# A transformer layer with ternary weights: raw weight pieces loaded once instead of twice

**Trace summary.** How to read it: one execution, slowest core, us unless ns; L and a number is a source line. 1 busy time by engine, 2 the same in 40 slices (tenths; PEclk the granted TensorE clock), 3 DMA queues, 4 the chain that set the end, 5 groups by cost and what they waited for, 6 DMA issues and landing times.

```text
span 1329.5 us, 28424 instructions
## 1 busy us (share of the span) xinstructions
PE 1295.6 (97%) x9996; PEld 914.3 (69%) x9996; DVE 940.9 (71%) x2421; ACT 796.2 (60%) x1468; POOL 708.0 (53%) x959
## 2 busy tenths in 40 slices
PE   9888999999999999999999999999999999999997
PEld 6566766767677676777677676777667777666775
DVE  6776988776778767886778767787778767634333
ACT  3787887666666665657566566656656566533332
POOL 3355698645555556555456456555465463425432
PEclk9998999999999999999999999999999999999999
DMA  7897848866577586875678666885758646610000
GB/s 231 265 285 231 245 139 204 195 132 130 126 174 172 108 161 144 158 150 122 141 149 171 137 124 139 174 158 119 150 119 171 135 98 122 126 36 25 25 17 32
DMA packets 397276, 190.75 MB, mean 143 GB/s; under 512 B 318800, under 2 KB 372432, under 8 KB 397136
## 3 DMA queue, kind: packets, MB, share of 16 engines
q1 hardware_dynamic: 396272, 187.37, 62.8%
q10 hardware_dynamic: 864, 1.57, 0.4%
HBM read 84.48 MB, written 25.17 MB: 82 GB/s over the span
## 4 chain that ended last, share of the span: by engine, by line
PE 86%; DVE 4%; DMA 4%; issue 2%; POOL 2%; ACT 2%; SPq 1%; POOLq 0%; DVEq 0%; ACTq 0%
PE J L1631 28%; PE Y L1649 16%; PE J L1568 13%; PE J L1578 8%; PE J L1559 7%; PE S L1631 5%; PE O L1543 4%; PE S L1511 3%; DMA spill<-split 2%; PE Y L1519 1%; DMA W<-in_w_qkv 1%; DVE swp L1227 0%; DVE prob L1290 0%; POOL swp L859 0%; PE S L1507 0%
## 5 line engine op out<-in xcount | busy, mean ns | idle before, releaser
L1649 PE MATMUL Y<-down_q,room 128*128 128x512 fp8e4 x1024 | 262.3, 379 | 0.6 <-DVE room L1358 0.6
L1568 PE MATMUL J<-xnT,W 128*128 128x512 f32 x512 | 243.8, 602 | 1.3 <-ACT xnT L1002 1.2
L1043 ACT ACTIVATE prob<-prob,peak 128x256 f32<-128x256 f32 x512 | 229.8, 498 | 20.6 <-DVE peak L1290 20.2
L1290 DVE CUSTOM_DVE_ANT_0 prob<-S,band,neg_score_scale 128x256 f32<-128x256 f32 x512 | 225.5, 478 | 9.7 <-PE S L1508 3.2
L1631 PE MATMUL J<-xT,gate_q 128*128 128x256 f16 x1760 | 211.7, 274 | 5.1 <-DVE room L1344 5.1
L1631 PE MATMUL J<-xT,up_q 128*128 128x256 f16 x1776 | 212.0, 273 | 0.0
L1631 PEld LDWEIGHTS J<-xT,gate_q 128*128 128x128 fp8e4 x1760 | 172.0, 98 | 51.1 <-DVE room L1344 9.6
L1096 ACT ACTIVATE room<-J,sig_scale 128x512 f32<-128x512 f32 x111 | 76.2, 687 | 214.7 <-PE J L1631 214.7
L1631 PEld LDWEIGHTS J<-xT,up_q 128*128 128x128 fp8e4 x1776 | 173.4, 98 | 43.7 <-DVE room L1352 1.6
L1344 DVE SCALAR_TENSOR_TENSOR room<-room,J 128x512 f32<-128x512 f32 x111 | 76.2, 687 | 174.3 <-ACT room L1096 174.2
L893 POOL TENSOR_TENSOR o_n<-o_raw,rinv 128x128 f32<-128x128 f32 x128 | 53.1, 415 | 269.3 <-DVE rinv L1319 269.2
(11 more groups left out here) (159 smaller groups left out, 2029.7 us busy)
## 6 DMA issues: line engine op xcount, KB each, us to landing
spill<-split SPq DMA_DIRECT2D x64, 256.0 KB, 2.5
Qp<-spill SPq DMA_DIRECT2D x127, 128.0 KB, 2.9
Kp<-spill SPq DMA_DIRECT2D x125, 128.0 KB, 3.0
x_in<-in_x SPq DMA_DIRECT2D x32, 256.0 KB, 3.7
X<-in_x SPq DMA_DIRECT2D x32, 256.0 KB, 3.9
out_x<-X SPq DMA_DIRECT2D x32, 256.0 KB, 3.4
Kc<-Kp SPq DMA_DIRECT2D x32, 128.0 KB, 3.0
room<-in_w_gate SPq DMA_DIRECT2D x8, 512.0 KB, 6.8
```

Source lines behind the costliest of these rows:

```text
L1043: e = nc.scalar.activation(prob[:, prob_home(U), a, :], prob[:, prob_home(U), a, :], ACT.Exp, bias=peak[:, prob_home(U), a:a + 1], scale=-1.0)
L1290: e = nc.vector.tensor_tensor_reduce(out=prob[:, prob_home(U), a, :], in0=S_ps[U % 2][:, a * 2 * P:(a + 1) * 2 * P], in1=mask[:], scale=ne ...
L1568: e = pe.matmul(dst[:], W[:, part, c, g * P:(g + 1) * P], xnT[:, c, :], start=(c == 0), stop=(c == DC - 1))
L1649: e = pe.matmul(Y_ps[t][:], h[:, q % HELD, part, (a * HT + t) * P:(a * HT + t + 1) * P], down_q[:, 2 * pair + a, :], start=(pair == 0 and ...
```

**Timings so far.**

| what | value |
|---|---|
| time, median of 3 | 1329.83 us (1327.91 to 1330.48) |
| profiled execution | 1331.63 us, span 1329.5 us |
| TensorE (PE) busy | 1295.6 us, 97% |
| VectorE, ScalarE, GpSimd busy | 71%, 60%, 53% |
| mean granted TensorE clock | 0.992 |
| DMA | 190.75 MB, mean 143 GB/s |
| read from HBM | 84.48 MB |
| chain that ended last | PE 86%, DVE 4%, DMA 4%, issue 2%, POOL 2%, ACT 2% |

**Reference program.**

```python
x = x + layernorm(attention(layernorm(x)))      # 16 heads of 32, rotary, causal window of 128
x = x + layernorm(ffn(layernorm(x)))

def ternary_quant(w):
    scale = mean(abs(w)) + 1e-8
    return clip(round(w / scale), -1, 1) * scale

def ffn(x):                                      # W_up, W_gate: 2048 x 512, W_down: 512 x 2048
    return (silu(x @ wu.T) * (x @ wg.T)) @ wd.T  # wu, wg, wd = ternary_quant(...)
```

**Change tried.** Each raw piece is loaded once. It stays in one of nine places (the five of before and the four of `room`) from its load until it has been cut; the absolute sum no longer overwrites it, its element output goes to `xs`, which nothing reads at that time. Sums, loads and cuts have new slots: the first matrix is cut in slots 9 to 24 (before: 9 to 36), the second in 33 to 46 (37 to 52), the third in 53 to 68 as before. The second and third mean are formed in slots 32 and 52 (21 and 36). Signs come two slots behind their rounding. The first users of `room` and `xs` in the feed-forward stage wait for the last cut or sum there. The ones ahead of the first score are 12 instead of 24.

```diff
+SUM_AT = [-2, -1, 0, 1, 2, 4, 5, 6,
+          8, 17, 19, 21, 23, 25, 27, 30,
+          35, 39, 41, 43, 45, 46, 48, 50]
+LOAD_AT = [-1, -1, -1, -1, -1, -1, -1, 3,
+           5, 14, 16, 18, 20, 22, 24, 27,
+           29, 36, 38, 40, 42, 43, 45, 47]
+HOME = [7, 8, 3, 2, 1, 4, 0, 5,
+        6, 7, 8, 3, 2, 1, 4, 0,
+        5, 6, 7, 8, 3, 2, 1, 4]
...
-WARM_UP = [14, 0, 4, 2, 3, 24]
+WARM_UP = [14, 0, 4, 2, 3, 12]
...
-SUM_SLOTS = {8: 0, 21: 1, 36: 2}
+SUM_SLOTS = {8: 0, 32: 1, 52: 2}
...
         def cut_slot(c):
 
-            if c < CUT_SLOWLY:
-                return CUT_FIRST + 2 * c + (1 if c >= CUT_SLOWLY - 2 else 0)
-            return CUT_FIRST + CUT_SLOWLY + c
+            n, k = divmod(c, CHUNKS)
+            return 33 + 7 * k // 8 if n == 1 else (9, 0, 53)[n] + k
...
+        def load_raw(engine, m):
 
             n, k = divmod(m, PIECES)
-            at_least(engine, abs_done, m - 3)
-            where = sum_raw[:, m % 4, :]
+            before = [p for p in range(m) if HOME[p] == HOME[m]]
+            if before:
+                engine.wait_ge(cut_done, 2 * (before[-1] + 1))
+            where = raw[HOME[m]]
...
-            engine.dma_start(where, weights(n, k * PIECE)).then_inc(sum_loaded[m % 4], 16)
+            engine.dma_start(where, weights(n, k * PIECE)).then_inc(raw_loaded[HOME[m]], 16)
...
-            def load_for_cut(m):
-                n, k = divmod(m, PIECES)
-                earlier = [k for k in range(m) if cut_home(k) == cut_home(m)]
-                if earlier:
-                    sp.wait_ge(cut_done, 2 * (earlier[-1] + 1))
...
-                sp.dma_start(where, weights(n, k * PIECE)).then_inc(cut_loaded[cut_home(m)], 16)
...
             def absolute_sum(m):
 
-                act.wait_ge(sum_loaded[m % 4], 16 * (m // 4 + 1))
-                piece = sum_raw[:, m % 4, :]
-                nc.scalar.activation(piece, piece, ACT.Abs,
+                act.wait_ge(raw_loaded[HOME[m]], 16 * turn_at_home(m))
+                at_least(act, abs_done, m)
+                nc.scalar.activation(unread, raw[HOME[m]], ACT.Abs,
...
             def gate_curve(q):
 
                 act.wait_ge(up_done, q + 1)
+                if q < 2:
+                    act.wait_ge(cut_done, 2 * (last_at_home(5) + 1))
```

More of the change, by code:

```diff
@@ L61 @@
 PIECES = D * F // P // PIECE
-AHEAD = 4
-CUT_FIRST = 9
-CUT_SLOWLY = 12
+SUM_AT = [-2, -1, 0, 1, 2, 4, 5, 6,
[7 more added lines that the diff above has]
+        5, 6, 7, 8, 3, 2, 1, 4]
 EARLY = 56
@@ L356, in layer @@
         h = room[:, 4 * CHUNK:].bitcast(F16).rearrange("p (b s n) -> p b s n", b=HELD, s=2)
-        sum_raw = room[:].rearrange("p (b n) -> p b n", b=4)
         y2 = sb("y2", [P, HT, D])
         ones = xf[:, 0:P]
-        cut_raw = [parts[:].bitcast(F32).rearrange("p b s k -> p (b s k)"), y2[:].rearrange("p t d -> p (t d)"),
-                                       xT[:, 1].bitcast(F32).rearrange("p t c q -> p (t c q)"),
-                    X1[:, TT:TT + 2].rearrange("p t d -> p (t d)"), X1[:, TT + 2:].rearrange("p t d -> p (t d)")]
+        raw = [parts[:].bitcast(F32).rearrange("p b s k -> p (b s k)"), y2[:].rearrange("p t d -> p (t d)"),
+               xT[:, 1].bitcast(F32).rearrange("p t c q -> p (t c q)"),
+               X1[:, TT:TT + 2].rearrange("p t d -> p (t d)"), X1[:, TT + 2:].rearrange("p t d -> p (t d)")
+               ] + [room[:, b * PIECE:(b + 1) * PIECE] for b in range(4)]
+        unread = xs[:].rearrange("p s k -> p (s k)")
         st_z, mv_z = sb("st_z", [P, HT, 6]), sb("mv_z", [P, HT, 2])
@@ L395, in layer @@
         ff_turned = sems("ff_turned", HT)
-        sum_loaded, cut_loaded = sems("sum_loaded", 4), sems("cut_loaded", 5)
+        raw_loaded = sems("raw_loaded", 9)
         stored = sems("stored", 2 * TT)
@@ L507, in ff_emptied, with turn_at_home, last_at_home @@
                 at_least(engine, hid_done, n + 1)
[L509 to L518, removed]
         def sums_at(s):
-            return [m for m in range(3 * PIECES) if sum_slot(m) == s]
+            return [m for m in range(3 * PIECES) if SUM_AT[m] == s]
         def cut_slot(c):
-            if c < CUT_SLOWLY:
-                return CUT_FIRST + 2 * c + (1 if c >= CUT_SLOWLY - 2 else 0)
-            return CUT_FIRST + CUT_SLOWLY + c
+            n, k = divmod(c, CHUNKS)
+            return 33 + 7 * k // 8 if n == 1 else (9, 0, 53)[n] + k
         def cut_chunks_at(s):
             return [c for c in range(3 * CHUNKS) if cut_slot(c) == s]
-        def sign_slot(c):
-            return cut_slot(c) + (3 if c < 2 * CHUNKS else 2)
         def signs_at(s):
[L536 to L549, removed]
+            return [c for c in range(3 * CHUNKS) if cut_slot(c) + 2 == s]
+        def turn_at_home(m):
+            return sum(HOME[k] == HOME[m] for k in range(m + 1))
+        def last_at_home(home):
+            return max(m for m in range(3 * PIECES) if HOME[m] == home)
         def weights(n, begin):
@@ L559, in weights @@
             return rows[:, first:first + PIECE // cols, :]
-        def load_for_sum(engine, m):
+        def load_raw(engine, m):
             n, k = divmod(m, PIECES)
-            at_least(engine, abs_done, m - 3)
-            where = sum_raw[:, m % 4, :]
+            before = [p for p in range(m) if HOME[p] == HOME[m]]
+            if before:
+                engine.wait_ge(cut_done, 2 * (before[-1] + 1))
+            where = raw[HOME[m]]
             if n == 2:
                 where = where.rearrange("p (c n) -> p c n", n=D)
-            engine.dma_start(where, weights(n, k * PIECE)).then_inc(sum_loaded[m % 4], 16)
+            engine.dma_start(where, weights(n, k * PIECE)).then_inc(raw_loaded[HOME[m]], 16)
         def pack_q_row(engine, row, g):
@@ L580, in cut_chunk @@
         def cut_chunk(c):
-            return cut_raw[cut_home(c // 2)][:, c % 2 * CHUNK:(c % 2 + 1) * CHUNK]
+            return raw[HOME[c // 2]][:, c % 2 * CHUNK:(c % 2 + 1) * CHUNK]
         block = ctx.enter_context(nc.Block())
@@ L596, in load_x1 @@
                 if tile == 1:
-                    homed = [m for m in range(3 * PIECES) if cut_home(m) == 3 + t // 2]
-                    sp.wait_ge(cut_done, 2 * (homed[-1] + 1))
+                    sp.wait_ge(cut_done, 2 * (last_at_home(3 + t // 2) + 1))
                 at_least(sp, stored[k], 16 * (tile // 2))
@@ L605, in store @@
                 sp.dma_start(out_rows[:, n, :], X1[:, k, :]).then_inc(stored[k], 16)
-            def load_for_cut(m):
-                n, k = divmod(m, PIECES)
-                earlier = [k for k in range(m) if cut_home(k) == cut_home(m)]
-                if earlier:
-                    sp.wait_ge(cut_done, 2 * (earlier[-1] + 1))
-                where = cut_raw[cut_home(m)]
-                if n == 2:
-                    where = where.rearrange("p (c n) -> p c n", n=D)
-                sp.dma_start(where, weights(n, k * PIECE)).then_inc(cut_loaded[cut_home(m)], 16)
             def turn_hidden_input(n):
@@ L622, in turn_hidden_input @@
                 if half == 1:
-                    homed = [m for m in range(3 * PIECES) if cut_home(m) == 2]
-                    sp.wait_ge(cut_done, 2 * (homed[-1] + 1))
+                    sp.wait_ge(cut_done, 2 * (last_at_home(2) + 1))
                 sp.dma_start_transpose(out=xT[:, half % 2, t], in_=xs[:].rearrange("p s k -> p (s k)")
@@ L718, in _ @@
             sp.wait_ge(k_packed, 64)
-            for m in range(AHEAD // 2, AHEAD):
-                load_for_sum(sp, m)
+            for m in (2, 3):
+                load_raw(sp, m)
             spill_q(0, 1)
-            load_for_sum(sp, AHEAD)
+            load_raw(sp, 4)
             for t in range(TT):
                 load_x(1, t)
-            load_for_sum(sp, AHEAD + 1)
+            load_raw(sp, 5)
             spill_k(0, 1)
+            load_raw(sp, 6)
             pack_q(0, 1)
@@ L739, in _ @@
                             turn_hidden_input(half * HT + t)
-                for m in range(AHEAD, 3 * PIECES):
-                    if s == load_slot(m):
-                        load_for_sum(sp, m)
+                for m in range(3 * PIECES):
+                    if s == LOAD_AT[m]:
+                        load_raw(sp, m)
                 for move, g, ahead in first[u] if i == 0 and u in first else later[u] if i >= 2 and u in later else moves.get(u, ()):
@@ L751, in _ @@
                     load_tables(i + 1)
-                for m in range(3 * PIECES):
-                    if s == cut_load_slot(m):
-                        load_for_cut(m)
                 first_load = 22 if i else 27
@@ L916, in to_whole @@
                 n, m = c // CHUNKS, c // 2
-                pool.wait_ge(cut_loaded[cut_home(m)], 16 * cut_turn(m))
+                pool.wait_ge(raw_loaded[HOME[m]], 16 * turn_at_home(m))
                 pool.wait_ge(inverses, n + 1)
@@ L1087, in ff_high @@
                 act.wait_ge(xf_done, n + 1)
+                act.wait_ge(abs_done, 3 * PIECES)
                 if n:
@@ L1100, in hidden_high @@
```

(8 more changed lines are left out.)

**After the run.** The kernel needs nearly the same time, 0.48% less.

The kernel after takes 1321.74 us (median of 5, 1319.43 to 1322.62) against 1329.33 us (median of 5, 1327.91 to 1330.48): a ratio of 0.9952, 95% interval 0.9939 to 0.9964, or 6.4 us less by the ratio and 7.6 us by the medians.

What follows compares the result with a forecast made beforehand. TensorE is busy nearly all the time once the feed-forward stage runs, so only the first 240 us can win or lose. 1329.8 - 7 - 1 + 1 = 1322.8, about 1322.5 us, range 1313 to 1330 us.

Steps and rivals of the forecast that it cites:

- a lighter load on the DMA engines in the first 240 us: First 240 us: removing 24 loads of 512 KB, 12.6 MB, saves an estimated 39 us of transfer time at 326 GB/s.
- four stretches: 74 to 80, 104 to 110, 110 to 116, 220 to 230 us: 14.3 us of idle time and clock, half counted, 7 us.
- the ones: Ahead of the first score: 12 fewer save 3.3 us of TensorE, mostly turned into a later wait; 1 us counted.
- the late third mean: Slot 52, just ahead of the first hidden input and the third matrix's first rounding: costs 1 us.
- The price of the clock: In the slow stretches: granted clock of 0.72, 0.57 and 0.84 costs about 1.68, 2.58 and 1.60 us more.
- The stretch at 74 to 80 us: Q and K round trips, DMA engines full: TensorE idle 2.04 us, clock about 1.68 us more; half counted as gain.
- The stretch at 104 to 116 us: TensorE idle 2.62 us in 104 to 110 and 1.80 in 110 to 116, clock about 2.58 us more; half counted.
- the wait for the rotary table: On the chain of waits in the first 240 us: the sine table load took 3.82 us.
- The stretch at 220 to 230 us: Start of the feed-forward stage: TensorE idle 1.93 us, clock about 1.60 us more; half counted as gain.
- The long spill: Q and K round trips: one spill on the chain of waits took 9.24 us, against a median of 2.5 us.

**Why the forecast time came out right, and which of its steps did not.**

**Main cause: the bytes of the second loads.** The prediction held that the gain comes from a lighter load on the DMA engines in the first 240 us. With only the bytes of the second loads taken from the kernel before (16 KB each instead of 512 KB, all slots and waits kept) it took 1323.88 us against 1329.9 us, ratio 0.9961: 5.2 of the 6.4 us, and the rest is within the intervals. With as many bytes read again in the kernel after, as 24 copies of 512 KB from DRAM to DRAM that nobody waits for, it took 1332.39 us against 1328.62 us for before, and the gain was gone; these copies also write 12.6 MB, so its excess over before is no measure of the loads. With both loads kept and only the new slots and 12 ones taken it took 1331.16 us, ratio 1.0018. So it is shown that fewer bytes are enough for most of the 0.48%, and that the new slots without them bring nothing in sum. At one place, the rotary table below, the new slots did as much as the whole change.

**The sum came out right, 1322.5 forecast and 1321.74 measured, although its parts did not; that is partly luck.** It counted half of the idle and slow time of four stretches, 7 us, plus 1 us for the ones, less 1 us for the late third mean. In the traces one stretch kept nothing, one gave nearly all it had, the ones gave nothing and the late mean cost nothing, so that errors to both sides cancel in part. The traces also differ by 10.4 us where the runs differ by 6.4 us by the ratio, so the sizes below are those of one execution each. The price of the clock was too high as well: it was taken over each whole stretch, idle time included. TensorE was busy 3.96, 4.20 and 8.07 us in the three slow ones, at 0.72, 0.57 and 0.84, so over the busy time alone it is, as an estimate, 3.96 x 0.28 + 4.20 x 0.43 + 8.07 x 0.16 = 4.2 us instead of 5.9.

**The stretch at 74 to 80 us brought nothing.** The prediction counted its 3.7 us of idle time and clock like the others, as DMA load on the Q and K round trips. What held it was GpSimd, which stood waiting for the first of the second loads, with the rotation (`swp`) queued behind it. Before:

```profile
68.22 0.69 POOL L919 TENSOR_SCALAR parts<-parts,inv_mean 128x512 f32<-128x512 f32 x1 [3.43 <-DMA parts<-in_w_up]
70.84 1.27 POOL L859 TENSOR_TENSOR swp<-swp,sinT 128x512 f32<-128x512 f32 x1
```

and after, with the piece already in place:

```profile
65.12 0.69 POOL L894 TENSOR_SCALAR room<-room,inv_mean 128x512 f32<-128x512 f32 x1
```

That wait went with the second load, and slot 19 came 3.1 us earlier. With the second loads cut to 16 KB but kept, the wait stayed (3.98 us; slot 15 at 80.57 us, before 80.69). But the gain was lost three slots later to a limit that the prediction did not look at. ScalarE is busy 19.80 of 20 us between 80 and 100 us (before 19.64), it has made 11 signs by then instead of 5, and TensorE waits 2.02 us for its copy of the transposed input. From slot 21 to 22 the kernel after takes 7.5 us, before 4.1 us. That ScalarE is this limit is read from the chain; no run changed it alone. The chain of after there:

```profile
88.24 0.72 ACT up_q L1114
88.96 0.80 ACT prob L1018 x2
89.76 1.15 ACT xnT L977 x2
90.91 0.48 ACT turned L1027
91.39 0.38 ACT xs L1106
```

**The stretch at 104 to 116 us brought nearly all it had, 6.0 us of 7.0.** Here the wait for the rotary table was named, but too low: the chain's 3.82 us for the sine table leaves out the 3.52 us behind it called "issue", in which VectorE still waited for the table (6.4 and 7.7 us from issue to landing for cosine and sine). It is the largest term, and halving it was wrong. It went altogether because the tables are issued 8.6 us earlier, at 88.7 instead of 97.3 us. The earlier issue is mostly the work of the slots and not of the bytes: with the second loads cut to 16 KB in the kernel before, the tables were still issued at 97.2 us, landed 1.6 and 2.5 us sooner, and gave 3.6 us of the 6.0. With both loads whole and only the new slots, they were issued at 90.9 us, VectorE did not wait, and the stretch gave all 6.0 us; that kernel lost them again by slot 50, 8.3 us behind after, where GpSimd waited 7.92 us for a second load.

**The stretch at 220 to 230 us brought 2.7 us of its 3.5, and 1.4 us more came ahead of it.** The transposing transfer that took 5.04 us on the chain before is off it after. With the second loads cut to 16 KB it is off the chain too, and the start of this stage gave the same 2.7 us. With the last 8 of the 24 copies put back into the kernel after, the first `down` matmul came 1.7 us later, and the kernel took 1322.82 us.

**The ones brought 0, not 1 us.** The prediction took the 12 ones fewer for 3.3 us of TensorE, the length of their records, and let 1 us of it through. The records overlap, and each multiplication of ones is two matmuls in the trace. Before, and after:

```profile
29.61 5.52 PE L1597 MATMUL O<-xf 128*128 128x128 f32 x48
29.46 2.84 PE L1579 MATMUL O<-xf 128*128 128x128 f32 x24
```

So 2.7 us were saved, 0.85 us of them turned into a wait for the packed K, and the first score came 1.8 us earlier. By slot 8 nothing was left: it starts at 59.63 us, and with the 24 ones put back at 59.48 us, in a kernel of 1320.89 us. The wait for the next packed Q and K was 3.07 us with 12 ones and 2.83 us with 24, and the clock between 36 and 58 us was 0.86 and 0.92.

**The late third mean cost nothing, where 1 us was counted.** Slots 50 to 53 took 9.17 us before and 9.28 after.

**The long spill was not the second loads' doing, and cost little by itself.** The prediction led with the spill of 9.24 us. With the second loads cut to 16 KB it still took 9.05 us, and the kernel had most of its gain. With both loads whole and the new slots the packing behind it was issued after 6.0 us, and there was no gain. With 9 copies of 512 KB put back in slots 2 to 13 of the kernel after, it took 9.96 us again, but the kernel lost only 1.9 us (1324.16 us). It costs as far as it delays what stands behind it in SyncE's queue, above all the table load. All 24 copies cost 9.6 us; how much of that belongs to the 7 in slots 15 to 34 alone stays open.

**What to carry to other kernels.**

A redundant load costs what stands behind it: find the transfer that someone waits for, here a table of 256 KB, and count the bytes and the waits ahead of it in its queue. Fewer bytes make it land sooner, other slots make it issue sooner; try them apart, as here either helped the same stretch, but only fewer bytes the whole kernel. Read "issue" ahead of an instruction together with the landing time of its operand before calling it free of a cause. A gain in one slot is worth something only if the next engine in the chain has room; mark the same points in both traces and see which differences are still there at the end.

**What the runs showed of the hardware.**

A transfer's size said little while the DMA engines were full. The first second load, of 512 KB, was issued at 62.86 us and landed 5.26 us later, at 68.12. Cut to 16 KB it was issued at 63.67 and landed at 68.07, and the next two took 8.5 and 8.8 us (10.0 and 10.0 at 512 KB):

```profile
63.67 4.40 DMA parts<-in_w_up
```

The Trainium skill, "DMA: Bandwidth & Descriptors", section "Queues, rings and completion order", says that each DMA engine consumes descriptors in ring order, and that the semaphore's increment lands only after that engine's earlier writes. The trace agrees: the spill of 256 KB issued 0.4 us ahead of that small load landed at 67.9 us, 0.1 us before it.

The same page, section "Anatomy of one DMA — SWDGE (gpsimd) path", says that DMA engines do not wait on semaphores, the issuing sequencer does. SyncE's queue shows it: the packing behind a spill was issued 9.3 us later before and 2.9 us after, and the table loads, which stand behind it, moved too.

A spill of 256 KB has a median of 2.5 us over the kernel. It took 9.24 us with ten 512 KB loads and one of 1 MB issued between 60 and 81 us, 9.05 us with three of the ten cut to 16 KB, and 11.02 us with nine DRAM-to-DRAM copies and one load of 512 KB in place of the ten.
